# Twelve row slots, zero products in the gaps of three openings, and two reordered first steps in a fused feed-forward, attention, feed-forward block

## The chip, the core and the metric

The kernel runs on one core of a Trainium2 chip. Its time is the device time of one execution in microseconds (us), the median of several. Five engines run side by side and meet at semaphores: TensorE (PE in the profile, PEld its weight loads), VectorE (DVE), ScalarE (ACT), GpSimd (POOL), and SyncE (SP), which only issues DMAs here. TensorE works at a granted clock: 1.00 is 2.4 GHz, 0.50 is 1.2 GHz.

## The reference, cut to what matters

```python
x = hidden_states                              # 8 x 256 tokens x 128
x = x + 0.5 * ffn(layernorm(x))
x = x + attention(layernorm(x))
x = x + 0.5 * ffn(layernorm(x))

def ffn(x):                                    # 8 experts, one chosen per token
    p = softmax(x @ Wr + br); top = argmax(p)
    h = gelu(x @ W1[top] + b1[top])            # 128 -> 512
    return (h @ W2[top] + b2[top]) * max(p)    # 512 -> 128

def attention(x):                              # linear attention, 8 heads of 16
    q, k, v, g = rope(x @ Wq.T), rope(x @ Wk.T), x @ Wv.T, x @ Wg.T
    kv, ksum, vsum = einsum('bshd,bshe->bhde', k, v), k.sum(1), v.sum(1)
    o = (q @ kv * scale + vsum) / (q @ ksum * scale + 256)
    return ((o + conv5(v)) * g) @ Wo.T
```

## The kernel before, in words

**Experts.** The 2048 tokens are sorted by their expert into 23 tiles of 128 rows (`NT`). For each tile TensorE does three things: `turn(n)` (L1171) transposes its 128x128 rows into the bank pair 6 and 7; `hidden(n)` (L1183 to L1185) makes the 512 hidden columns of four blocks, each from three float16 products of high and low parts; `project(n)` (L1194, L1196) adds the bias product and four float32 products. Between them ScalarE writes the high part `xh` of the turned tile (L463), VectorE the low part `xl` (L865), ScalarE the activation `act` (L469) and the result `ybuf` (L479, L491). `experts(f)` (L1200) writes out TensorE's order: turn 0, hidden 0, turns 1 and 2, hidden 1, and then in a loop turn i+3, hidden i+2, projection i. Each engine works through its own program in order.

**Weights and rows.** All eight experts' weights stand in `table`; a ring of six copies holds those of a tile, filled by VectorE's two copies (L874, L875) or by a DMA from SP (L314). Tiles from the 16th of the last stage on read the table itself. The rows stand in `ringX`, a ring of `RX` slots. In the first stage POOL gathers them from `rows0` (L392); in the last one SP loads them from `rows1` (L320) once the scatters (L418) have landed, at row numbers that it reads from `rowtab` (L318). `wait_slot_x` (defined behind `wait_weights`) holds a load until its slot is free: a slot last used in the first stage when that tile is turned, a slot of the last stage when that tile's rows have been scattered to `out` (L424, `placed`), since the eviction reads them too.

**Between the stages.** Results of the first stage go to `sorted_y` (ACT's queue, L483), and POOL gathers them back in token order (L399), 128 tokens at a time. VectorE adds them to `x` (`add_ffn`, L915), takes statistics (L672, L675), and normalizes half of each step (L691), ScalarE the other half (L438). Attention runs in four steps of 512 tokens: TensorE transposes (L1221), ScalarE writes the high part with its row sums (L515), VectorE the low part `xal` (`low_attention`, L972), and then come means (L1304, L1306), keys and values by rows (L1253 to L1255), queries, gates and the convolution (L1261 to L1263), with the rotation on VectorE (L935 to L966).

**Last routing.** While the last attention steps run, VectorE places tokens for the last stage in three groups (`place1`), POOL scatters their rows, and VectorE makes the tables of tiles: five early tiles after two groups (`tables_ready` 2), ten more after all (`tables_ready` 3), eight fixed ones last. In `first_copies(1)` to `fixed_rows()` this work is interleaved by hand with the low parts of the first four tiles.

**Zeros.** `keep_busy(count)` (L1124) issues products of a zero tile, 128x512 float16, into a bank that is not in use. Nobody waits for them, but TensorE works through them in order.

Of the kernel before, what the change touches and what calls it, by code (L numbers as in the profile page):

```python
# [7 lines left out]
P = 128  # L8
# [6 lines left out]
NT = (TOKENS - EXPERTS) // P + EXPERTS  # L15
# [2 lines left out]
EARLY = -(-(3 * TOKENS // 4 - EXPERTS * (P - 1)) // P)  # L18
FIXED = NT - EXPERTS
MID = FIXED - EARLY  # L20
RING, RW, RX, RY = 3, 6, 8, 6
YGROUP = 3
TAPS = 5
EPS = 1e-5
# [76 lines left out]
def program(nc, x_in, w1_in, bias_in, w2_in, wattn_in, lepe_in, taps_in, cf_in, ch_in, sel_in, out):  # L101
    with ExitStack() as ctx:
# [189 lines left out]
        @block.sync  # L292
        def _(sp):
            for c in range(4):
                sp.dma_start(x[:, 4 * c:4 * c + 4, :], x_in[c * STEP:(c + 1) * STEP, :].rearrange("(t p) d -> p t d", p=P)
                             ).then_inc(x_loaded[c], 16)
            for h in range(4):
                own = slice(2 * h, 2 * h + 2)
                sp.dma_start(w1f[:, own, :], w1_in[:, own, :]).then_inc(w1_loaded[h], 16)
            for h in range(4):  # L300
                own = slice(2 * h, 2 * h + 2)
                sp.dma_start(table[:, own, HIDDEN:2 * HIDDEN], w2_in[:, own, :]).then_inc(w2_loaded, 16)
            for c in (1, 2, 3, 0):
                sp.wait_ge(xn_ready[c], 1)
                sp.dma_start(rows0[c * STEP:(c + 1) * STEP, :].rearrange("(t p) d -> p t d", p=P), xn[:, 4 * c:4 * c + 4, :]
                             ).then_inc(rows0_written, 16)

            def load_weights(n):
                if fixed(n) or copied(n):
                    return  # L310
                e = sp.value_load(expert[0:1, n:n + 1], min_val=0, max_val=EXPERTS - 1)
                if n >= RW:
                    sp.wait_ge(y_ready, n - RW + 1)
                sp.dma_start(ring[:, n % RW, :], table[:, bass.ds(e, 1), :]).then_inc(w_landed[n % RW], 16)  # L314

            def load_rows(n):

                r = sp.value_load(rowtab[0:1, n - NT:n - NT + 1], min_val=0, max_val=ROWS1 - P)  # L318
                wait_slot_x(sp, n)
                sp.dma_start(ringX[:, n % RX, :], rows1[bass.ds(r, P), :]).then_inc(x_landed[n % RX], 16)  # L320

            sp.dma_start(cf[:, C_MASK:], cf_in[:, C_MASK:]).then_inc(attn_loaded, 16)
            sp.dma_start(wattn[:], wattn_in).then_inc(attn_loaded, 16)
            sp.dma_start(lepe_b[:], lepe_in).then_inc(attn_loaded, 16)
            sp.dma_start(taps[:], taps_in.to_broadcast([P, TAPS, P])).then_inc(attn_loaded, 16)
            sp.wait_ge(tables_ready, 1)
            sp.wait_ge(w1_low, EXPERTS)
            sp.wait_ge(w2_loaded, 64)
            for n in range(NT):
                load_weights(n)  # L330

            sp.wait_ge(pads_set, 1)
            for t in range(NB // 2, NB):
                sp.wait_ge(back_done[t], 16)
            flat = padrow[:].rearrange("p k w -> p (k w)")
            for c in range(4):
                sp.dma_start(rows1[0:PADBASE, :].rearrange("(e c p k) w -> c p e (k w)", e=EXPERTS, c=4, k=PADROWS)[c],
                             flat[:, None, :].to_broadcast([P, EXPERTS, PADROWS * PAY])).then_inc(cleared, 16)
            sp.dma_start(rows1[PADBASE:ROWS1, :].rearrange("(b p k) w -> p b (k w)", p=P, k=PADROWS),
                         flat[:, None, :].to_broadcast([P, 2, PADROWS * PAY])).then_inc(cleared, 16)  # L340

            sp.wait_ge(tables_ready, 2)
            for i in range(EARLY):
                load_weights(NT + i)
            for g, count in enumerate((8, 4)):
                sp.wait_ge(scattered[g], 16 * count)
            for i in range(EARLY):
                load_rows(NT + i)
            sp.wait_ge(tables_ready, 3)
            sp.wait_ge(scattered[2], 16 * 4)  # L350
            for i in range(EARLY, NT):
                if i == FIXED:
                    sp.wait_ge(fixed_ready, 1)
                load_rows(NT + i)
            for s in range(RY):
                sp.wait_ge(placed[s], 16 * len(range(s, NT, RY)))

# [71 lines left out]
        def _(sc):  # L429
            def deviations(u):  # L430
                sc.wait_ge(stats_ready, u + 1)
                nc.scalar.activation(std[u][:], mv[u][:, :, 1], ACT.Sqrt, bias=eps[:]).then_inc(std_ready, 1)
# [78 lines left out]
            def norm_attention(a):  # L511

                sc.wait_ge(att_turned, a + 1)
                for b in range(2):
                    last = nc.scalar.activation(xah[a][:, b, TAPS // 2:TAPS // 2 + SEQ], bank[5][:, b * SEQ:(b + 1) * SEQ], ACT.Copy,  # L515
                                                accum_out=xsum[a][:, b:b + 1])
                last.then_inc(xah_ready, 1)
# [36 lines left out]
            def means(a):  # L554

                sc.wait_ge(means_ready, a + 1)
                if a > 1:
                    sc.wait_ge(gated_ready, a - 1)
                nc.scalar.activation(vneg[:, a % 2, :, :], bank[0][:, 0:2 * P].rearrange("p (b d) -> p b d", b=2), ACT.Copy,
                                     scale=-1.0 / SEQ)  # L560
                nc.scalar.activation(vbias[:, a % 2, :], bank[0][:, 2 * P:2 * P + 2], ACT.Identity, scale=WSCALE / SEQ,
                                     bias=lepe64[:]).then_inc(means_copied, 1)
# [46 lines left out]

            experts(0, first_norms)  # L610
            norm_attention(0)
            deviations(U_ATT + 1)
            means(0)
            normalize_attention(1)
            values(0)
            norm_attention(1)
# [40 lines left out]
        def _(v):  # L657
# [251 lines left out]
                if f == 1:  # L909
                    add_rows(NT - 1)  # L910

            def add_ffn(t0):
                for t in range(t0, t0 + 4):
                    v.wait_ge(back_done[t], 16)
                    last = nc.vector.scalar_tensor_tensor(out=x[:, t, :], in0=yback[:, t, :], scalar=coef[:, t:t + 1],  # L915
                                                          in1=x[:, t, :], op0=ALU.mult, op1=ALU.add)
                link(last)

            def arrive(a):

                add_ffn(4 * a)
                stats(U_ATT + a)

            def norm_attention(a):

                scales(U_ATT + a, 1)
                normalize(U_ATT + a, 1, (4 * a, 4 * a + 1), lambda t: xn[:, t, :]).then_inc(att_xn[0], 1)
# [40 lines left out]
            def low_attention(a):  # L968

                v.wait_ge(xah_ready, a + 1)  # L970
                own = slice(TAPS // 2, TAPS // 2 + SEQ)
                nc.vector.tensor_tensor(xal[a][:, :, own], two(bank[5][:]), xah[a][:, :, own], ALU.subtract).then_inc(xaT_ready, 1)  # L972
# [76 lines left out]
            v.wait_ge(rows0_written, 64)  # L1049
            arrive(0)  # L1050
            norm_attention(0)
            arrive(1)
            low_attention(0)
            norm_attention(1)
            v.wait_ge(attn_loaded, 64)
            rope_k(0)
# [61 lines left out]

        @block.tensor
        def _(pe):  # L1120
            def keep_busy(count):

                for _ in range(count):
                    nc.tensor.matmul(bank[4][:], warm[:, 0:P], warm[:], start=True, stop=True)  # L1124

            def raw_turn(k, t0, b):

# [36 lines left out]
            def turn(n):  # L1164
                if n < NT:
                    pe.wait_ge(x_gathered[n % RX], 16 * (n // RX + 1))
                else:
                    pe.wait_ge(x_landed[n % RX], 16 * ((n - NT) // RX + 1))
                if n >= 2:
                    pe.wait_ge(xl_ready, n - 1)  # L1170
                nc.tensor.transpose(bank[6 + n % 2][:, 0:P], ringX[:, n % RX, 1:D + 1], ident).then_inc(tile_turned, 1)  # L1171
# [28 lines left out]
            def experts(f):  # L1200
                n0 = f * NT
                turn(n0)
                hidden(n0)
                turn(n0 + 1)
                turn(n0 + 2)
                hidden(n0 + 1)
                for i in range(NT):
                    if i + 3 < NT:
                        turn(n0 + i + 3)
                    if i + 2 < NT:  # L1210
                        hidden(n0 + i + 2)
                    project(n0 + i)

            def norm_attention(a):

# [175 lines left out]
            for e in range(EXPERTS):  # L1391
# [2 lines left out]
                w1_remainder(e)  # L1394
                if e + 2 < EXPERTS:
                    w1_basis(e + 2)
            keep_busy(8)
            pe.wait_ge(tables_ready, 1)
            pe.wait_ge(w1_low, EXPERTS)
            experts(0)  # L1400
            norm_attention(0)
            means(0)
            keys(0)
            values_by_rows(0)
            queries(0)
# [96 lines left out]
```

## Time and profile before

| what | us |
|---|---|
| three runs | 213.26, 214.81, 215.24; median 214.81 |
| the profiled execution | 213.58 |
| its span, from the first to the last instruction | 211.8 |
| TensorE busy | 179.2 (85%), mean granted clock 0.921 |
| VectorE, ScalarE, GpSimd busy | 128.4, 107.2, 90.3 |

Times in the profile count from the start of the span. The first expert stage runs from about 29 to 76 us, attention to about 147, the last expert stage to 202, and the last scatters and waits to 211.8. The page has the busy shares in 40 slices of 5.3 us; a digit is in tenths. The chain of waits follows the last instruction back through what released each step. A busy span of TensorE includes the tail of the pipeline, so that starts of consecutive instructions, not their durations, tell its pace.

### The profile page before, as it was taken

What the parts mean: (1) busy time and instruction counts of PE and PEld (TensorE: products, weight loads), DVE (VectorE), ACT (ScalarE), POOL (GpSimd) and SP (SyncE); (2) the same over time, 40 slices, a digit from 0 to 9 for tenths busy, and PEclk for the clock granted to TensorE, in tenths of its full rate; (3) what the DMA queues carried; (4) which work ended last, traced back from release to release, by engine and by line L of the source; (5) the groups of instructions that cost most, each with busy time, mean ns of one, the idle gap of its engine ahead of it and who ended that gap; (6) DMA issues with size and microseconds to landing.
All of it is one profiled execution on the core that took longest, in us unless ns stands there. A gap on an engine that the chain in (4) does not pass through costs nothing.

```text
span 211.8 us, 4808 instructions
## 1 busy us (share of the span) xinstructions
PE 179.2 (85%) x1569; PEld 145.3 (69%) x1569; DVE 128.4 (61%) x481; ACT 107.2 (51%) x260; POOL 90.3 (43%) x129
## 2 busy tenths in 40 slices
PE   7999958999999957998999896965879998898910
PEld 3754428999999946566768693733369988898900
DVE  0979945334242668487999959898676765233210
ACT  3567654455556764112442476476444655565510
POOL 6083077777612756700000001775522656354550
PEclk9999995899999995899999999996767999999995
DMA  6999734477764541269999100112621132221000
GB/s 171 364 394 364 280 136 150 152 208 266 172 255 169 157 111 37 52 215 387 379 378 376 36 0 0 51 53 96 218 55 49 47 85 75 57 54 41 16 22 0
DMA packets 22284, 32.46 MB, mean 153 GB/s; under 512 B 2650, under 2 KB 13022, under 8 KB 22260
## 3 DMA queue, kind: packets, MB, share of 16 engines
q1 hardware_dynamic: 16080, 25.25, 33.7%
q0 software_dynamic: 2496, 4.70, 8.7%
q10 hardware_dynamic: 3684, 2.21, 3.7%
q8 instruction: 13, 0.21, 0.4%
q14 instruction: 11, 0.09, 0.1%
HBM read 11.38 MB, written 14.41 MB: 122 GB/s over the span
## 4 chain that ended last, share of the span: by engine, by line
PE 46%; DVE 19%; DMA 17%; issue 6%; POOL 5%; ACT 2%; SPq 1%; POOLq 1%; ACTq 0%
PE bank L1196 12%; DMA ringX<-rows 5%; DMA out<-ybuf,ringX 5%; POOL w1f L399 3%; DMA x<-x_in 3%; PE bank L1184 3%; PE bank L1183 3%; PE bank L1185 3%; PE bank L1171 2%; PE bank L1124 2%; PE bank L1261 2%; PE bank L1262 2%; PE bank L1263 2%; PE bank L1134 2%; DVE inrow L757 2%
## 5 line engine op out<-in xcount | busy, mean ns | idle before, releaser
L1196 PE MATMUL bank<-ring,act 128*128 128x128 f32 x304 | 43.9, 290 | 0.0
L1196 PEld LDWEIGHTS bank<-ring,act 128*128 128x128 f32 x304 | 38.7, 200 | 0.0
L418 POOL DMA_INDIRECT rows<-pay,pos x16 | 15.5, 971 | 49.6 <-DVE pos L782 45.5
L424 POOL DMA_INDIRECT out<-ybuf,ringX x23 | 24.9, 1083 | 25.3 <-DVE ybuf L881 19.9
L469 ACT ACTIVATE act<-bank 128x512 f32<-128x512 f32 x46 | 27.5, 598 | 12.0 <-PE bank L1185 10.0
L865 DVE TENSOR_TENSOR xl<-bank,xh 128x128 f16<-128x128 f32 x46 | 13.3, 289 | 32.5 <-ACT xh L463 32.2
L1183 PE MATMUL bank<-xh,ring 128*128 128x128 f16 x152 | 30.1, 232 | 1.7 <-DVE xl L865 1.6
L392 POOL DMA_INDIRECT ringX<-rows,idx x23 | 23.0, 1000 | 17.2 <-DVE idx L766 9.1
L1184 PE MATMUL bank<-xl,ring 128*128 128x128 f16 x152 | 30.1, 232 | 0.0
L1185 PE MATMUL bank<-xh,ring 128*128 128x128 f16 x152 | 30.1, 232 | 0.0
L463 ACT CAST xh<-bank 128x128 f16<-128x128 f32 x46 | 12.2, 265 | 30.0 <-PE bank L1171 30.0
L399 POOL DMA_INDIRECT w1f<-sorted_y,pos x16 | 15.6, 978 | 15.0 <-DMA sorted_y<-ybuf 10.7
L874 DVE COPY ring<-table 128x1024 f16 x25 | 11.0, 438 | 15.5 <-issue 14.5
L1171 PE MATMUL bank<-cf,ringX 128*128 128x128 f32 x46 | 13.8, 299 | 6.8 <-DMA ringX<-rows 4.2
L1183 PEld LDWEIGHTS bank<-xh,ring 128*128 128x128 f16 x152 | 15.8, 104 | 2.3 <-issue 1.2
L1184 PEld LDWEIGHTS bank<-xl,ring 128*128 128x128 f16 x152 | 15.9, 105 | 0.6
L1185 PEld LDWEIGHTS bank<-xh,ring 128*128 128x128 f16 x152 | 15.9, 105 | 0.0
L1124 PE MATMUL bank<-warm 128*128 128x512 f16 x43 | 14.6, 479 | 1.3 <-POOL eps L361 1.3
L672 DVE BATCH_NORM_STATS2 bn<-x 128x6 f32<-128x128 f32 x48 | 10.2, 278 | 5.3 <-DMA x<-x_in 5.0
L1171 PEld LDWEIGHTS bank<-cf,ringX 128*128 128x128 f32 x46 | 6.8, 149 | 9.4 <-DMA ringX<-rows 5.2
L491 ACT ACTIVATE ybuf<-bank,ringX 128x128 f32<-128x128 f32 x23 | 10.6, 462 | 1.9 <-PE bank L1196 1.9
L881 DVE SCALAR_TENSOR_TENSOR ybuf<-ringX,ybuf 128x128 f32<-128x128 f32 x23 | 8.1, 352 | 5.0 <-ACT ybuf L491 3.8
(232 smaller groups left out, 415.7 us busy)
## 6 DMA issues: line engine op xcount, KB each, us to landing
rows<-padrow SPq DMA_DIRECT2D x4, 2128.0 KB, 15.9
ring<-table SPq DMA_DIRECT2D x13, 512.0 KB, 3.1
w1f<-w_in SPq DMA_DIRECT2D x4, 512.0 KB, 8.4
table<-w_in SPq DMA_DIRECT2D x4, 512.0 KB, 11.7
ringX<-rows SPq DMA_DIRECT2D x23, 66.5 KB, 1.9
sorted_y<-ybuf ACTq DMA_DIRECT2D x7, 192.0 KB, 3.3
x<-x_in SPq DMA_DIRECT2D x4, 256.0 KB, 5.5
rows<-xn SPq DMA_DIRECT2D x4, 256.0 KB, 5.3
```

What stands on the lines that cost most here:

```text
L392: nc.gpsimd.indirect_dma_start(out=ringX[:, n % RX, 1:D + 1], out_offset=None, in_=rows0, in_offset=bass.IndirectOffsetOnAxis(ap=idx[:, n: ...
L399: nc.gpsimd.indirect_dma_start(out=yback[:, t, :], out_offset=None, in_=sorted_y[0:tiles * P, :], in_offset=bass.IndirectOffsetOnAxis(ap=p ...
L418: nc.gpsimd.indirect_dma_start(out=rows1, out_offset=bass.IndirectOffsetOnAxis(ap=pos1[:, t:t + 1], axis=0), in_=pay[:, t, :], in_offset=N ...
L424: nc.gpsimd.indirect_dma_start(out=out, out_offset=bass.IndirectOffsetOnAxis(ap=ringX[:, n % RX, IDX:IDX + 1].bitcast(U32), axis=0), in_=y ...
L469: nc.scalar.activation(act[:, n % RING, :], bank[n % RING][:], ACT.Gelu, scale=1.0 / WSCALE).then_inc(gelu_ready, 1)
L865: nc.vector.tensor_tensor(xl[:, n % RING, :], bank[6 + n % 2][:, 0:P], xh[:, n % RING, :], ALU.subtract).then_inc(xl_ready, 1)
L1124: nc.tensor.matmul(bank[4][:], warm[:, 0:P], warm[:], start=True, stop=True)
L1171: nc.tensor.transpose(bank[6 + n % 2][:, 0:P], ringX[:, n % RX, 1:D + 1], ident).then_inc(tile_turned, 1)
L1183: nc.tensor.matmul(o, hi, xh[:, r, :], start=True, stop=False)
L1184: nc.tensor.matmul(o, hi, xl[:, r, :], start=False, stop=False)
L1185: last = nc.tensor.matmul(o, lo, xh[:, r, :], start=False, stop=True)
L1196: last = nc.tensor.matmul(o, act[:, n % RING, c * P:(c + 1) * P], weights_of(n)[1][:, c * P:(c + 1) * P], start=False, stop=(c == HC - 1))
```

## The change: what it does

- `RX` goes from 8 to 12.
- SP, last stage: it issues the weight load of the second tile, then waits for the first two groups' scatters, then issues the rows of tiles 0 and 1, whose numbers it has read before that wait, then for each of tiles 2 to 4 the weights and the rows. Ahead of the wait for the third group it reads two row numbers too.
- `keep_busy` takes a bank. Ahead of the first stage 12 products stand instead of 8. In `experts`, 3 stand behind turn 0, in the first stage 4 more behind hidden 0. Behind the first stage 4 stand ahead of `norm_attention(0)`, 4 behind it and 3 behind `means(0)`: 25 more in all.
- `project(n0)` goes ahead of turn 3 and hidden 2.
- Attention's first step: VectorE adds two of the second step's four blocks, then computes `low_attention(0)`, then adds the other two. ScalarE evacuates the means of step 0 before it takes the deviations of step 1.

```diff
-RING, RW, RX, RY = 3, 6, 8, 6
+RING, RW, RX, RY = 3, 6, 12, 6
...
+            def row_of(n):
+                return sp.value_load(rowtab[0:1, n - NT:n - NT + 1], min_val=0, max_val=ROWS1 - P)
+
+            def load_rows(n, r=None):
+
+                if r is None:
+                    r = row_of(n)
                 wait_slot_x(sp, n)
...
             sp.wait_ge(tables_ready, 2)
-            for i in range(EARLY):
-                load_weights(NT + i)
+            ahead = [row_of(NT + i) for i in range(2)]
+            load_weights(NT + 1)
             for g, count in enumerate((8, 4)):
                 sp.wait_ge(scattered[g], 16 * count)
-            for i in range(EARLY):
+            for i in range(2):
+                load_rows(NT + i, ahead[i])
+            for i in range(2, EARLY):
+                load_weights(NT + i)
                 load_rows(NT + i)
             sp.wait_ge(tables_ready, 3)
+            ahead = [row_of(NT + EARLY + i) for i in range(2)]
             sp.wait_ge(scattered[2], 16 * 4)
             for i in range(EARLY, NT):
                 if i == FIXED:
                     sp.wait_ge(fixed_ready, 1)
-                load_rows(NT + i)
+                load_rows(NT + i, ahead[i - EARLY] if i < EARLY + 2 else None)
...
             norm_attention(0)
+            means(0)
             deviations(U_ATT + 1)
-            means(0)
             normalize_attention(1)
...
             norm_attention(0)
-            arrive(1)
+            add_ffn(4, 6)
             low_attention(0)
+            add_ffn(6, 8)
+            stats(U_ATT + 1)
             norm_attention(1)
...
                 n0 = f * NT
                 turn(n0)
+                keep_busy(3)
                 hidden(n0)
+                if f == 0:
+                    keep_busy(4)
                 turn(n0 + 1)
                 turn(n0 + 2)
                 hidden(n0 + 1)
+                project(n0)
                 for i in range(NT):
                     if i + 3 < NT:
                         turn(n0 + i + 3)
                     if i + 2 < NT:
                         hidden(n0 + i + 2)
-                    project(n0 + i)
+                    if i:
+                        project(n0 + i)
...
-            keep_busy(8)
+            keep_busy(12)
             pe.wait_ge(tables_ready, 1)
             pe.wait_ge(w1_low, EXPERTS)
             experts(0)
+            keep_busy(4, 2)
             norm_attention(0)
+            keep_busy(4, 2)
             means(0)
+            keep_busy(3, 2)
             keys(0)
```

## Rows read from the trace of the kernel before

**Rows 1.** The page: TensorE's busy share and its granted clock in 40 slices.

```profile
PE 179.2 (85%) x1569; PEld 145.3 (69%) x1569; DVE 128.4 (61%) x481; ACT 107.2 (51%) x260; POOL 90.3 (43%) x129
...
PEclk9999995899999995899999999996767999999995
```

**Rows 2.** The chain of waits from 143 us on: start, duration in us, what.

```profile
147.89 3.42 PE bank L1124 x8
...
152.98 3.43 DMA ringX<-rows
...
162.60 0.12 PE bank L1171
...
164.56 3.60 DMA out<-ybuf,ringX
...
168.32 1.76 DMA ringX<-rows
...
183.71 0.95 PE bank L1196 x8
...
185.49 0.95 PE bank L1196 x8
...
196.32 0.11 PE bank L1171
```

**Rows 3.** Waits of SP's queue: us in total, times, longest us.

```profile
SPq L320 <- DMA out<-ybuf,ringX: 13.3, 8, 3.5
```

**Rows 4.** Windows: busy us of each engine, granted clock (PEclk), DMA share, GB/s.

```profile
31.73:38.56 6.83, 5.96 (x43) 5.72 (x44) 3.08 (x10) 2.59 (x8) 5.17 (x5) 0.50 0.37 127
...
79.52:86.34 6.82, 5.37 (x34) 3.79 (x33) 4.80 (x17) 2.20 (x6) 4.72 (x5) 0.50 0.15 38
...
144.37:151.19 6.82, 5.16 (x16) 1.81 (x16) 5.08 (x31) 4.08 (x9) 2.82 (x3) 0.50 0.52 194
...
154.61:161.44 6.83, 5.73 (x44) 5.31 (x42) 5.41 (x24) 2.08 (x5) 0.32 (x1) 0.50 0.21 53
```

**Rows 5.** TensorE's timeline, 28 to 41 us: start, us, instruction, [idle before, releaser].

```profile
29.44 0.30 PE L1171 MATMUL bank<-cf,ringX 128*128 128x128 f32 x1 [1.39 <-DMA ringX<-rows,idx]
30.52 0.22 PE L1183 MATMUL bank<-xh,ring 128*128 128x128 f16 x1 [0.77 <-DVE xl L865]
...
32.60 0.47 PE L1171 MATMUL bank<-cf,ringX 128*128 128x128 f32 x1 [1.13 <-DMA ringX<-rows,idx]
```

**Rows 6.** TensorE's timeline, 76 to 91 us.

```profile
77.33 0.63 PE L1221 MATMUL bank<-cf,xn 128*128 128x128 f32 x4 [0.96 <-ACT xn L438]
78.98 0.69 PE L1304 MATMUL bank<-wattn,xsum 128*128 128x128 f32 x4 [1.02 <-ACT xah L515]
...
81.35 0.29 PE L1253 MATMUL bank<-wah,xah 128*128 128x128 f16 x1 [1.46 <-DVE xal L972]
...
89.85 0.71 PE L1304 MATMUL bank<-wattn,xsum 128*128 128x128 f32 x4
```

**Rows 7.** The chain of waits from 30 to 42 us, the second projection.

```profile
39.07 0.95 PE bank L1196 x8
```

**Rows 8.** VectorE's timeline, 76 to 90 us.

```profile
79.05 0.35 DVE L915 SCALAR_TENSOR_TENSOR x<-w1f,coef,x 128x128 f32<-128x128 f32 x1 [0.79 <-DMA w1f<-sorted_y,pos]
...
80.63 0.66 DVE L972 TENSOR_TENSOR xal<-bank,xah 128x512 f16<-128x512 f32 x1
...
82.92 0.69 DVE L935 TENSOR_TENSOR t<-bank,cf 128x512 f32<-128x512 f32 x1 [0.54 <-PE bank L1255]
...
87.91 0.69 DVE L972 TENSOR_TENSOR xal<-bank,xah 128x512 f16<-128x512 f32 x1 [2.91 <-ACT xah L515]
```

**Rows 9.** The timeline of SP's queue, 149 to 153 us.

```profile
149.33 3.99 SPq L320 DMA_DIRECT2D ringX<-rows  x4
```

**Rows 10.** VectorE's timeline, 149 to 164 us: `xl` of the last stage's tiles.

```profile
153.83 0.29 DVE L865 TENSOR_TENSOR xl<-bank,xh 128x128 f16<-128x128 f32 x1 [0.75 <-ACT xh L463]
...
160.78 0.28 DVE L865 TENSOR_TENSOR xl<-bank,xh 128x128 f16<-128x128 f32 x1
```

More of the change, by code:

```diff
@@ L314, in load_weights @@
                 sp.dma_start(ring[:, n % RW, :], table[:, bass.ds(e, 1), :]).then_inc(w_landed[n % RW], 16)
-            def load_rows(n):
-                r = sp.value_load(rowtab[0:1, n - NT:n - NT + 1], min_val=0, max_val=ROWS1 - P)
+            def row_of(n):
[3 more added lines that the diff above has]
+                    r = row_of(n)
                 wait_slot_x(sp, n)
@@ L910, in other_tiles, with add_ffn @@
                     add_rows(NT - 1)
-            def add_ffn(t0):
-                for t in range(t0, t0 + 4):
+            def add_ffn(t0, t1):
+                for t in range(t0, t1):
                     v.wait_ge(back_done[t], 16)
@@ L919, in arrive @@
             def arrive(a):
-                add_ffn(4 * a)
+                add_ffn(4 * a, 4 * a + 4)
                 stats(U_ATT + a)
@@ L1120, in _, with keep_busy @@
         def _(pe):
-            def keep_busy(count):
+            def keep_busy(count, b=4):
                 for _ in range(count):
-                    nc.tensor.matmul(bank[4][:], warm[:, 0:P], warm[:], start=True, stop=True)
+                    nc.tensor.matmul(bank[b][:], warm[:, 0:P], warm[:], start=True, stop=True)
             def raw_turn(k, t0, b):
```

## The prediction, made before the changed kernel ran

> **What bounds the kernel now.** I read the page's busy shares first, then the chain of waits, then the clock by stretches, then the timelines of single engines at the three places where a stage opens. TensorE is busy for 85% of the span, and its clock row has four dips [rows 1]. So nearly everywhere the end is set by TensorE itself, and the time to be had is its idle time and its time at the low clock.
>
> In the last stage an undisturbed tile takes 1.78 us, the distance between two projections at the full clock (183.71 and 185.49) [rows 2]. From the sixth turn at 162.60 to the last at 196.32 lie 33.72 us for 17 tiles, and 17 x 1.78 is 30.3. The chain says where the other 3.4 us went: a scatter of finished rows to `out` takes 3.60 us, after it the load of the next rows into the freed slot takes 1.76, and only then TensorE turns the tile (164.56, 168.32) [rows 2]. SP stood 13.3 us, eight times, on exactly that: its row load waits for the scatter of eight tiles ago [rows 3].
>
> The low clock (granted 0.50, 1.2 GHz) lies in four stretches [rows 4]. Three hold the openings: the first expert stage (31.73 to 38.56), attention (79.52 to 86.34), the second expert stage (154.61 to 161.44). Each comes behind idle TensorE: gaps of 1.39, 0.77 and 1.13 us [rows 5], one of 1.46 ahead of the keys, which ended with VectorE's `xal` [rows 6], and the wait for tile 3's rows at the last (152.98) [rows 2]. The fourth (144.37 to 151.19) is the close of attention, where small VectorE steps set the pace.
>
> **Part 1, twelve slots.** Ring slots go from 8 to 12, so the load of tile i waits for the scatter of tile i-12. A turn runs three tiles ahead of its projection. With eight slots the freed slot has 5 tiles, 8.9 us, for projection, eviction, scatter and load; with twelve it has 9 tiles, 16 us, against about 3.60 + 1.76 us of transfers and some 4 us of engine work and issue. The waits go. Gain 3.4 us, between 2.4 (another wait shows, next late is VectorE's copy of weights) and 3.5. In the first stage no wait on a slot stands on TensorE's path: zero there.
>
> **Part 2, first opening.** Eight zero products become twelve ahead of it; a zero product takes 3.42/8 = 0.43 us at the low clock (147.89) [rows 2], so about 0.22 at the full one, and four more (0.9) fit into the 1.39 us gap. Three more behind turn 0 (0.65) fit into 0.77. Four behind the first hidden products push turn 1 back by that, to about 32.05. From turn to hidden products is 1.08 us (29.44 to 30.52) [rows 5], so the second hidden starts at 33.1. A tile's parts at the full clock are 0.12 for the turn, 0.95 plus 0.06 for the projection, so 0.65 for the hidden products. Then 0.65, projection 0 (now ahead of turn 3, its activation long done) 1.0, and twice 0.77 for turn and hidden: projection 1 starts at 36.3, where it was at 39.07 [rows 7]. That is 2.8; ScalarE, which makes the first activation ahead of the third tile's high part, may hold one step by a tenth or two. I take 2.5, between -0.9 (clock still low, four zeros in the way) and 2.8. The last tiles, their stores, the sort back and attention's inputs all hang on this chain, so the gain is carried.
>
> **Part 3, attention's opening.** VectorE computed `xal` at 80.63, behind the rows that landed at 79.05 and their statistics [rows 8]. Now it comes after two of the four additions, when ScalarE has the high part (79 us), and ends at 79.5. TensorE: four zeros behind the last projection and four behind the transposes lie in gaps of 0.96 and 1.02 us [rows 6]; the three behind the means end near 80.4, and the keys start there, not at 81.35, and at the full clock: 24 row products 1.3 us, 6 wide ones 1.3. The second step's transposes start at 83.1 (their normalization is 0.55 later, since `xal` went ahead), some 3 us earlier than behind keys, values and queries at the low clock. ScalarE's evacuation of the means goes ahead of the deviations, which would now be later; it keeps the queries free. VectorE's rotation of the keys starts at 82.9 as before [rows 8], runs 2.1 us, and then finds the high part ready: its wait of 2.91 us before the second `xal` (87.91) [rows 8] closes, and the means of the second step (89.85) [rows 6] move to about 87.0. Gain 2.8, I take 2.6; between -1 (zeros at the low clock, 11 x 0.43 against gaps of 3.4 in all) and 2.9. The later gathers move with stage one only, and TensorE waits for none of them. What follows is TensorE and VectorE in turn without long waits, so this gain is carried too.
>
> **Part 4, second opening.** Four row loads from 149.33 took SP 3.99 us, 1.2 us each, most of it for reading the row's number [rows 9]. Now two numbers are read ahead of the waits and only one weight load comes first: I estimate the first row load 0.9 us sooner, the second and third more; the other weight load now stands between the third and the fourth. Row 3 landed 3.43 us after its issue at 152.98 and TensorE waited for it [rows 2]. Now projection 0 stands before that turn and fills the time. But VectorE does not move: its low parts of tiles 1 to 4 (four rows, 153.83 the first and 160.78 the last) are spaced by its own copies and tables [rows 10], and the hidden products cannot precede them. Hidden 4 starts at 161.1 and takes 0.65, projection 2 takes 1.0, and turn 6 falls at 162.8, where it stood one tile after turn 5, at 162.60 + 1.78 = 164.4. Gain 1.6 less what the pipeline hides, 1.4; I take 1.3 (if the clock drops all the same 0.4; at worst -0.5, since two more numbers are read before row 5 may be issued). The reads by themselves and the earlier first row: zero, hidden by VectorE.
>
> **Sum.** 3.4 + 2.5 + 2.6 + 1.3 = 9.8 us. The profiled execution took 213.58 (span 211.8 and 1.8 around it), so 203.8. The three timed runs have a median of 214.81; with the profiled one the four average 214.2, 0.6 above it. Predicted: 204.4.
>
> **A rule against it.** The rows say that a low stretch costs up to half its 6.8 us: at 1.2 GHz eight zeros took 3.42 us. The Trainium skill, TensorE: Matmul & The Clock Gate, section "What's actually happening", says that for modelling the cost of the clock's ramp is under 1% of a typical kernel's span. By that rule parts 2 and 3 together with the clock's share of part 4 would bring at most 2.1 us and the time would be about 208. That is the first rival by another road.
>
> **Rivals.** (a) The low clock costs or comes as before in one of the first two openings: the gaps are only bridged, or the waits behind them were the bound. For: gaps of about half a us remain between turn 2 and hidden 1. Against: the clock rose at 151.19 on zeros alone. Time 204.4 + 2.6 = 207.0, chance 0.20; in both, 209.5, chance 0.05.
> (b) The low clock moves into the close of attention, where TensorE has idle gaps of its own (part of 127 to 141 us) and which nothing fills. At most half a stretch, 3.4: 207.8, chance 0.10.
> (c) The slot wait is followed by another one: VectorE's copies give it about 1.75 us a tile while weights are copied, as much as TensorE. If that or a scatter takes the stalls' place, 3.4 is lost: 207.8, chance 0.05.
> (d) Slower: the zeros are in the way. Twenty-five were added; where the data come earlier than the zeros end, and at the low clock, they cost up to 10.7 us, in the openings of stage one and attention above all. Without parts 2 and 3 the sum stands at 209.5 (213.58 - 4.7 + 0.6), so 5.3 us of them on the path bring it to before's 214.8 and 7.5 to 217.0, which is the time of this case. Against: their gaps hold over 6 us [rows 5, 6]. Chance 0.02.
> The forecast keeps 0.58, with its own range 202.0 to 206.0.
>
> **Numbers.** The range reaches down to all upper bounds together (213.58 - 3.5 - 2.8 - 2.9 - 1.4 = 203.0, less 1 for a shorter close) and up over (a), (b) and (c): 202.0 to 209.0; outside lie (a) twice, (d) and the tails, under 0.2. A change under 1% (2.1 us) is one that a measurement of this kernel can't tell from none: faster 0.96, same 0.02, slower 0.02.
>
> **What would show it.** Right: no wait of SP's row loads on a scatter; 1.78 us between projections from the sixth tile to the last; full clock from the start to the close of attention; the second projection at 36.3; VectorE without wait ahead of the second `xal`; turn 6 of the last stage 1.4 us earlier against the first row's scatter wait. Wrong: a low clock row at an opening (part 2 or 3 lost), zeros in the chain of waits with the data already there (d), or VectorE copies in the chain of the last stage (c).

## The result and the profile after

The changed kernel takes 207.53 us in the median of four runs (205.84 to 207.88), before takes 215.03 in the same session (213.26 to 217.02). The ratio is 0.966, with a 95% interval of 0.957 to 0.975: faster by 3.4%. (Ratios here leave out executions over 1.5% above the fastest of their kernel, so for before they go by its quicker ones and can differ from the quotient of the medians.) The profiled execution took 207.88, its span is 206.1: 5.7 us less than the 211.8 of before. The forecast was 204.4, range 202.0 to 209.0.

Since neither kernel's order depends on data, the two spans can be cut at the same instructions and compared piece by piece. The table does it with the starts of TensorE's instructions; a "turn" is the transposing product of an expert tile, counted from 0 in each stage.

| from | to | before | after | forecast of the change |
|---|---|---|---|---|
| start | turn 0, first stage | 29.44 | 31.08 | 0 |
| turn 0 | turn 6 | 12.19 | 9.77 | -2.5 |
| turn 6 | turn 22 | 28.51 | 29.11 | 0 |
| turn 22 | step 0's transposes | 7.18 | 7.18 | 0 |
| step 0's transposes | step 1's means | 12.52 | 9.37 | -2.6 |
| step 1's means | step 3's denominators | 42.90 | 42.90 | 0 |
| step 3's denominators | step 3's output projection | 6.30 | 7.63 | 0, rival (b) up to +3.4 |
| step 3's output projection | turn 6, last stage | 25.16 | 24.91 | -1.3 |
| turn 6 | turn 22 | 31.95 | 28.51 | -3.4 |
| turn 22 | end of span | 15.62 | 15.62 | 0 |

Three pieces are equal to 0.03 us. Of the others, three came close to the forecast, one hardly moved, and three grew that the sum had at zero. First the page: TensorE is busy for 88%, and in the clock row [rows 1] the dips at the first two openings are gone, but one near the front and a broad one ahead of the last stage stand instead.

```profile
PE 181.4 (88%) x1594; PEld 144.1 (70%) x1594; DVE 129.2 (63%) x481; ACT 107.1 (52%) x260; POOL 89.3 (43%) x129
...
PEclk9988999999999999999999999678759999999975
```

The windows of the changed kernel (busy us of each engine, granted clock, DMA share, GB/s) give the same places. The first two rows are the front, the next two the first two openings, now at 1.00 where [rows 4] had 0.50. The last three are low: two in attention's close, and one that ends at 153.87, 4.4 us behind the last stage's turn 0. Before, the answering stretch ended at 151.19, just ahead of its turn 0, and another followed [rows 4].

```profile
7.10:13.93 6.83, 6.83 (x55) 5.97 (x54) 4.79 (x26) 4.25 (x8) 2.80 (x5) 1.00 1.04 399
13.93:17.34 3.41, 3.41 (x5) 1.20 (x6) 3.17 (x11) 0.80 (x3) 3.41 (x8) 0.50 1.05 387
31.08:40.85 9.77, 9.20 (x100) 7.62 (x101) 4.75 (x15) 4.67 (x13) 7.64 (x8) 1.00 0.61 214
77.15:86.52 9.37, 9.07 (x68) 5.71 (x69) 7.24 (x24) 3.88 (x15) 5.26 (x6) 1.00 0.20 52
129.98:133.39 3.41, 3.41 (x16) 2.63 (x15) 1.81 (x11) 1.06 (x2) 2.50 (x4) 0.50 0.13 40
136.81:140.22 3.41, 3.17 (x12) 2.31 (x13) 2.91 (x14) 2.59 (x4) 1.30 (x2) 0.50 0.15 47
147.05:153.87 6.82, 5.32 (x27) 2.85 (x26) 3.13 (x17) 2.56 (x6) 3.91 (x4) 0.50 0.69 228
```

VectorE's timeline at attention's opening answers [rows 8]: `xal` at 78.75 instead of 80.63, and the second `xal` at 84.58 with no idle time in brackets, where 2.91 us stood.

```profile
78.75 0.69 DVE L980 TENSOR_TENSOR xal<-bank,xah 128x512 f16<-128x512 f32 x1 [1.56 <-ACT xah L523]
79.36 0.61 DVE L923 SCALAR_TENSOR_TENSOR x<-w1f,coef,x 128x128 f32<-128x128 f32 x2
...
84.58 0.69 DVE L980 TENSOR_TENSOR xal<-bank,xah 128x512 f16<-128x512 f32 x1
```

In the last stage SP still waits on scatters to `out`, but less (4.7 us, four times, against [rows 3]), and for rows that TensorE needs much later; the chain of waits from turn 6 to TensorE's last work at 196.1 holds TensorE alone, with projections 1.79 us apart (starts 161.17 and 162.96).

```profile
SPq L324 <- DMA out<-ybuf,ringX: 4.7, 4, 1.6
```

```profile
161.17 0.95 PE bank L1206 x8
...
162.96 0.95 PE bank L1206 x8
```

The opening before it is where the forecast fell short. TensorE's timeline from 148 us: turn 0 at 149.44 behind a wait for its row, three zeros at the low clock that take 1.28 us to the hidden products, these again at 0.107 apiece instead of 0.055, and turn 1 at 152.24: 2.80 us behind turn 0. Before it was 1.75. VectorE then waits 1.70 us for the high part of tile 1 (the last row below), where [rows 10] had 0.75.

```profile
149.44 0.45 PE L1181 MATMUL bank<-cf,ringX 128*128 128x128 f32 x1 [0.93 <-DMA ringX<-rows]
149.68 1.48 PE L1134 MATMUL bank<-warm 128*128 128x512 f16 x3
150.96 0.31 PE L1193 MATMUL bank<-xh,ring 128*128 128x128 f16 x1
...
152.24 0.63 PE L1181 MATMUL bank<-cf,ringX 128*128 128x128 f32 x2
```

```profile
153.05 0.29 DVE L873 TENSOR_TENSOR xl<-bank,xh 128x128 f16<-128x128 f32 x1 [1.70 <-ACT xh L471]
```

### The profile page after: what moved, and what is told of

Read it like the earlier page. It is cut to its first block, busy times and chain, and to the rows that moved or that the text cites. A ratio compares the mean times of both kernels' runs of the same rounds, so it can differ in the third digit from the quotient of the medians.

```text
span 206.1 us, 4859 instructions
## 1 busy us (share of the span) xinstructions
PE 181.4 (88%) x1594; PEld 144.1 (70%) x1594; DVE 129.2 (63%) x481; ACT 107.1 (52%) x260; POOL 89.3 (43%) x129
## 3 DMA queue, kind: packets, MB, share of 16 engines
HBM read 11.38 MB, written 14.41 MB: 125 GB/s over the span
## 4 chain that ended last, share of the span: by engine, by line
PE 64%; DVE 16%; DMA 6%; issue 4%; ACT 3%; POOL 2%; SPq 1%; DVEq 1%; POOLq 1%
PE bank L1206 18%; PE bank L1134 5%; PE bank L1193 5%; PE bank L1195 4%; PE bank L1194 4%; DMA ring<-table 3%; PE bank L1370 2%; PE bank L1144 2%; PE bank L1181 2%; PE bank L1276 2%; PE bank L1277 2%; PE bank L1278 2%; PE bank L1139 2%; PE bank L1347 2%; DVE inrow L765 2%
## 5 line engine op out<-in xcount | busy, mean ns | idle before, releaser
L1206 PE MATMUL bank<-ring,act 128*128 128x128 f32 x304 | 42.1, 282 | 0.0
L1206 PEld LDWEIGHTS bank<-ring,act 128*128 128x128 f32 x304 | 36.9, 192 | 0.0
L1193 PE MATMUL bank<-xh,ring 128*128 128x128 f16 x152 | 28.1, 222 | 2.9 <-issue 2.1
L1194 PE MATMUL bank<-xl,ring 128*128 128x128 f16 x152 | 28.1, 222 | 0.0
L1195 PE MATMUL bank<-xh,ring 128*128 128x128 f16 x152 | 28.1, 222 | 0.0
L471 ACT CAST xh<-bank 128x128 f16<-128x128 f32 x46 | 12.2, 266 | 24.5 <-PE bank L1181 24.5
L1134 PE MATMUL bank<-warm 128*128 128x512 f16 x68 | 21.6, 452 | 1.3 <-POOL eps L369 1.3
L882 DVE COPY ring<-table 128x1024 f16 x25 | 11.9, 476 | 15.0 <-issue 13.8
L1193 PEld LDWEIGHTS bank<-xh,ring 128*128 128x128 f16 x152 | 15.1, 99 | 5.4 <-issue 4.0
L1194 PEld LDWEIGHTS bank<-xl,ring 128*128 128x128 f16 x152 | 15.1, 99 | 0.5 <-issue 0.2
L1195 PEld LDWEIGHTS bank<-xh,ring 128*128 128x128 f16 x152 | 15.1, 100 | 0.0
L1181 PE MATMUL bank<-cf,ringX 128*128 128x128 f32 x46 | 12.9, 285 | 1.9 <-DMA ringX<-rows,idx 0.9
L680 DVE BATCH_NORM_STATS2 bn<-x 128x6 f32<-128x128 f32 x48 | 10.2, 276 | 5.4 <-DMA x<-x_in 5.2
L1134 PEld LDWEIGHTS bank<-warm 128*128 128x128 f16 x68 | 7.5, 115 | 7.7 <-issue 2.8
```

The lines of the kernel that those rows point to most:

```text
L1134: nc.tensor.matmul(bank[b][:], warm[:, 0:P], warm[:], start=True, stop=True)
L1193: nc.tensor.matmul(o, hi, xh[:, r, :], start=True, stop=False)
L1194: nc.tensor.matmul(o, hi, xl[:, r, :], start=False, stop=False)
L1195: last = nc.tensor.matmul(o, lo, xh[:, r, :], start=False, stop=True)
L1206: last = nc.tensor.matmul(o, act[:, n % RING, c * P:(c + 1) * P], weights_of(n)[1][:, c * P:(c + 1) * P], start=False, stop=(c == HC - 1))
```

## The experiments

Twelve kernels, three sessions; before ran beside each, with medians of 214.28, 214.90 and 215.16 us. The clock falls at other places from execution to execution, so a median hides what a piece costs. I read each profile by the pieces of the table and note where its clock was low. "Low" below gives those stretches, without the one behind TensorE's last work.

**Slots taken away, slots alone.** The first is the changed kernel, the second the kernel before.

```diff
-RING, RW, RX, RY = 3, 6, 12, 6
+RING, RW, RX, RY = 3, 6, 8, 6
```

```diff
-RING, RW, RX, RY = 3, 6, 8, 6
+RING, RW, RX, RY = 3, 6, 12, 6
```

> The changed kernel with eight row slots again. Theory A (the slots gave 3.4 us, turn 6 to turn 22 of the last stage 28.5 instead of 31.9 us): that stretch is 31.5 to 32.5 us again and the time 3.0 to 3.5 us above the changed kernel's. Theory B (with an earlier opening the scatters follow faster and eight slots hold back more): more than 4 us. Theory C (the slots also slowed the first stage, where POOL now runs four gathers further ahead and a weight transfer took 5.7 us): turn 6 to turn 22 of the first stage falls from 29.1 back to 28.5 us.

> The kernel before with twelve row slots and nothing else. Theory A (the slots are worth 3.4 us by themselves): turn 6 to turn 22 of the last stage 28.5 us instead of 31.9 and the time 3.0 to 3.5 us under before's, a ratio of 0.985. Theory B (they need the earlier row loads of the change): under 2 us. Theory C (a slower weight transfer in the first stage is theirs): turn 6 to turn 22 of the first stage above 28.8 us instead of 28.5.

With eight slots 209.59 us (208.36 to 210.50); turn 6 to turn 22 of the last stage takes 31.94. Slots alone give 212.06 (211.03 to 213.42), 2.2 under before's median, and 28.51 for that piece. SP's wait on scatters with eight slots, behind the full change, is close to what it was before [rows 3]:

```profile
SPq L324 <- DMA out<-ybuf,ringX: 12.8, 7, 4.0
```

So the piece is 31.94 or 31.95 us with eight slots and 28.51 with twelve, in all fourteen profiles of this case: 3.43 us, whatever else is changed. A holds for the piece in both, and misses the time in both: it wanted 3.0 to 3.5 us, and the medians differ by 2.1 (209.59 against 207.53) and 2.2. That is no contradiction to the piece, as the low stretches lay elsewhere: the slots alone had a wide one (148.8 to 162.4) and 13.62 us from turn 0 to turn 6. C was met by its own number in the slots alone, whose first stage's piece took 28.91 instead of 28.51. But with eight slots it stayed at 29.66, so the slots are not what stretches it.

**Zeros of the last stage taken away.**

```diff
                 turn(n0)
-                keep_busy(3)
+                if f == 0:
+                    keep_busy(3)
                 hidden(n0)
```

> The changed kernel without the three zero products behind turn 0 of the last stage. Theory A (they lay on the path at the low clock: 3 x 0.43 us there, turn 1 came 2.80 us behind turn 0 instead of 1.75): turn 1 comes 1.75 us behind turn 0 and turn 0 to turn 6 of the last stage shrinks from 12.5 to about 11.5 us, the time by about 1.0 us (207.5 to 206.5), also where the clock is still low there. Theory B (VectorE's chain of copies and tables sets this opening whatever TensorE does): turn 0 to turn 6 stays at 12.5, no change of time. Theory C (the zeros kept the clock up): a low stretch falls into tiles 1 to 4 and turn 0 to turn 6 grows by up to 2 us.

205.60 us (204.79 to 207.84). But turn 1 is still 2.46 us behind turn 0, and turn 0 to turn 6 takes 12.30, not 11.5; from the output projection to turn 6 it is 24.88 against 24.91. The clock was low from 141.8 to 152.1, over the opening. A mis-sized the zeros: 0.34 us of the distance went with them, the rest is the low clock's. The lower median comes from elsewhere in good part: this profile has its turn 0 of the first stage at 29.05 and its close at 6.31.

**Attention's close filled.** Beside the edit above:

```diff
                 gates(a + 1)
+                if a == 2:
+                    pe.wait_ge(k_used, 4)
+                    keep_busy(7, 2)
                 output(a)
...
             raw_of_step(3)
-            keep_busy(2)
+            keep_busy(6)
             logits_of_group(2)
-            keep_busy(2)
+            keep_busy(8)
```

> The changed kernel without the three zeros of the last stage and with 17 more zero products in the gaps of attention's close: 7 ahead of the third output projection, 4 more behind the last raw transposes, 6 more behind the last logits. Theory A (the close lost 1.3 us to the low clock, which came behind a gap of 1.64 us): the granted clock stays 1.00 from attention's opening to the last logits, denominators of the last step to its output projection take 6.3 us again instead of 7.6, and the time is 1.0 to 2.0 us under that of the kernel without the three zeros. Theory B (the small VectorE steps set this place, the clock costs nothing): no change. Theory C (the zeros now stand in the way of the third output projection and of the ranks): up to 2 us slower.

205.54 us (204.78 to 206.19). The close takes 6.30, the clock stays at 1.00 until 149.7, and turn 0 to turn 6 takes 11.76, with turn 1 1.77 us behind turn 0. The page's clock row has one dip left:

```profile
PEclk9999999999999999999999999999979999999995
```

A holds for the pieces. For the median it does not: 205.54 is 0.06 under 205.60. The profile without the fill was spared too, with 6.31 in the close. Over all profiles the close took 6.30 or 6.31 us in the five with the fill and in five of nine without; 7.62 to 7.67 in three and 9.23 in one, all with a low stretch in it. That the fill prevents it is likely, not shown. Each execution's mean granted clock says more: 0.940 to 0.949 in the four without the fill, 0.960 to 0.978 in the four with it, and 0.956 to 0.980 in all 22 executions of the five kernels that have it. So the fill keeps the clock up somewhere in every execution, and since the times of the two kernels hardly differ, most of the low clock that it takes away must have lain where it cost little.

**Attention's zeros taken away; the old order with the zeros.**

```diff
             experts(0)
-            keep_busy(4, 2)
             norm_attention(0)
-            keep_busy(4, 2)
             means(0)
-            keep_busy(3, 2)
             keys(0)
```

```diff
-            add_ffn(4, 6)
+            arrive(1)
             low_attention(0)
-            add_ffn(6, 8)
-            stats(U_ATT + 1)
...
             norm_attention(0)
-            means(0)
             deviations(U_ATT + 1)
+            means(0)
```

> The changed kernel without the eleven zero products around attention's opening; the new orders of VectorE and ScalarE stay. Measured so far from the transposes of step 0 to the means of step 1: before 12.52 us, changed 9.37. Theory A (most of the 3.15 us is the clock that the zeros keep up): a low stretch begins within the opening and the distance is 11 to 12 us, the time 1.5 to 2.5 us above the changed kernel's. Theory B (the order of VectorE's work gave it, the zeros nothing): at full or low clock it stays under 10 us. Theory C (the zeros are in the way): under 9.2 us.

> The changed kernel with attention's first step in the old order on VectorE and ScalarE, the zeros kept. Theory A (zeros and order each carry a part: the zeros keep the clock up, but the keys wait for the low part that comes 1.1 to 1.8 us later): from the transposes of step 0 to the means of step 1 10.2 to 11.2 us instead of 9.37, the clock full or low by where the wait ahead of the keys falls. Theory B (order gives nothing once the clock is full, as VectorE does the same work up to the rotation): 9.4 us. Theory C (the order is nearly all): over 12 us.

Without the zeros 208.01 us, spread over 204.59 to 211.77; the profiled execution kept the full clock through the opening and took 9.37 us there, as with them. So they save nothing where the clock stays up, and cost nothing. By its own words A fell in that execution and B held. Two of the four runs (209.87 and 211.77) are 5 and 7 us above the lowest; their mean granted clock was lower too (0.931 and 0.932, against 0.955 and 0.967), but whether the low clock lay in this opening, the one profile does not show. The clock stayed up here in all eleven profiles with the zeros, and in one of the three without them (this one; before and the slots alone had it low). That the zeros secure it is likely, not shown, as this one kept it with the new order alone.

With the old order, the zeros and a full clock the piece takes 9.94 (median 206.25, 205.08 to 212.66), between A's 10.2 and B's 9.4. The profile is of the execution that took 212.66; its excess lies mostly in the front, where turn 0 came at 34.78, and not in this piece. The keys wait for VectorE behind the last zeros:

```profile
83.56 0.81 PE L1132 MATMUL bank<-warm 128*128 128x512 f16 x3
85.09 0.23 PE L1266 MATMUL bank<-wah,xah 128*128 128x128 f16 x1 [0.73 <-DVE xal L980]
```

The order is worth 0.57 us, the clock 12.52 - 9.94 = 2.58.

**First opening without its zeros; projection 0 in its old place.** The second stands on the kernel without the last stage's zeros.

```diff
-            keep_busy(12)
+            keep_busy(8)
...
                 turn(n0)
-                keep_busy(3)
+                if f == 1:
+                    keep_busy(3)
                 hidden(n0)
-                if f == 0:
-                    keep_busy(4)
```

```diff
                 hidden(n0 + 1)
-                project(n0)
...
-                    if i:
-                        project(n0 + i)
+                    project(n0 + i)
```

> The changed kernel with eight zeros ahead of the first stage and none in its opening (eleven fewer). Measured so far from turn 0 to turn 6 of the first stage: before 12.19 us, changed 9.77, the slots alone 11.35 with half a low stretch in it. Theory A (zeros keep the clock up): a low stretch falls there and the distance is 11 to 12.2 us. Theory B (projection 0 ahead of turn 3 gives most, the zeros little): under 10.5 us even with the clock low. Theory C (four zeros behind hidden 0 delay turn 1 by 0.9 and cost as much where the clock stays up): 9.0 us at the full clock.

> The changed kernel without the three zeros of the last stage and with projection 0 in its old place in both expert stages. Theory A (projection 0 fills waits in both openings): turn 0 to turn 6 of the first stage 10.3 to 10.9 us instead of 9.77, of the last stage 12.5 to 13.5 at a full clock instead of 11.8. Theory B (only the clock counts): 9.8 and 11.8 us. Theory C (the old place lets hidden 2 start earlier and VectorE's chain of the last stage gains): last stage under 11.5 us.

Without the zeros 208.62 us (206.80 to 209.18) and 12.58 us from turn 0 to turn 6, low from 31.9 to 38.7: all of the first opening's gain is gone, though projection 0 stands early. So at the low clock the early projection shows no gain: before, without it, took 12.19. In the ten profiles that have the zeros and the early projection it is 9.77 every time, and the clock never fell there; in the three without zeros (before, slots alone, this one) it fell every time. A holds, though 12.58 lies above its 11 to 12.2. The page's clock row has the fall in its seventh and eighth slices, as before [rows 1]:

```profile
PEclk9999995799999999999999999978597999999995
```

With the old place of the projection the piece is 10.05 at the full clock: 0.28 us, B is nearly right. That kernel's 208.47 (207.79 to 210.29) and its 12.86 in the last opening come with low stretches over the whole close and opening (130.1 to 143.8, 147.2 to 160.8), so they say nothing of the projection's place there.

**Three tries at what the sum had not held.** All stand on the kernel with the filled close.

```diff
-            return n == 0 or n % 2 == 1 or n >= NT + EARLY
+            return n == 0 or n % 2 == 1 or RW <= n < NT or n >= NT + EARLY
```

```diff
             w1_basis(0)
-            w1_basis(1)
             ranks(0, NB, hot0)
+            w1_basis(1)
```

```diff
-            ahead = [row_of(NT + i) for i in range(2)]
-            load_weights(NT + 1)
+            for i in range(EARLY):
+                load_weights(NT + i)
...
-            for i in range(2):
-                load_rows(NT + i, ahead[i])
-            for i in range(2, EARLY):
-                load_weights(NT + i)
+            for i in range(EARLY):
                 load_rows(NT + i)
```

(The first goes with the counts of copies and landings, the third with the two reads ahead of the third group.)

> The kernel with the filled close, and in the first stage from tile 6 on VectorE copies every tile's weights, where SP's DMA brought every second one. Measured from turn 6 to turn 22 of the first stage: 28.51 to 29.88 us in ten profiles, with gaps of 0.2 to 0.9 us wherever a weight transfer took over 5 us. Theory A (these transfers, asked for only once the ring slot is free, are the whole of it): 28.5 us, no gap. Theory B (VectorE can't copy for each tile at TensorE's pace of 1.78 us): over 29.5 us. Theory C (something else stops TensorE there): gaps of the same size remain.

> The kernel with the filled close, and in the front part the ranks' products ahead of the second weights' basis product. Turn 0 of the first stage stood at 29.0 to 29.9 us in seven profiles and at 31.1, 31.2 and 34.8 in those three in which the clock fell between 11.7 and 14 us. Theory A (at the low clock the two basis products stand 3.9 us in front of the ranks): in an execution with the clock low there turn 0 comes at 30 or earlier; without it at 29.0 to 29.9 as before. Theory B (everything in the front is slower at the low clock): 31 to 35 in such an execution whatever the order. Theory C (the basis products are late now and hold up the tables): 1 us later in all.

> The kernel with the filled close, and SP in the order of the kernel before: both weight loads first, each row number read right ahead of its load. Measured with the new order from turn 0 to turn 6 of the last stage 11.76 us, from the third output projection to turn 0 12.57. Theory A (VectorE's chain covers SP's reading): turn 0 to turn 6 stays within 0.3 us of 11.8, and turn 0 up to 0.9 us later, half or more of it then hidden by VectorE. Theory B (the earlier rows are what let projection 0 and turn 3 go early): turn 0 to turn 6 over 12.5 us. Theory C (the second weight load late, between rows 2 and 3, cost something): under 11.5 us.

Copies by VectorE: 205.05 us (203.64 to 205.82). The piece took 29.09 in its profile, with one tile 0.59 us longer than the others. The chain of waits shows a copy's release, not a transfer, ahead of it: VectorE's second copy of a tile stands with 2.26 us, where such a copy takes 0.42.

```profile
58.23 0.09 DVE ring L882
58.57 2.26 DVE ring L883
```

In the changed kernel the same kind of gap followed a weight transfer of 5.71 us (median 3.4):

```profile
58.95 5.71 DMA ring<-table
```

So the transfers are one cause (A in the changed kernel) and not the whole (C here); what stretched the piece in this profile I leave open.

Ranks first: 205.31 us (205.12 to 207.21). Its clock fell at 14.9, and turn 0 came at 29.98, against 31.1 to 34.8 in the profiles without this edit that have a fall there. TensorE's timeline has the ranks ahead of the second basis product, and behind a wait for VectorE instead of behind TensorE:

```profile
15.22 0.39 PE L1153 MATMUL bank<-hot,ch 128*128 128x128 f16 x1 [1.43 <-DVE hot L717]
15.65 1.89 PE L1164 MATMUL bank<-w1f,cf 128*128 128x512 f32 x2
```

Turn 0 at 29.98 is within A's 30, but the fall came 1 us later here than in most. The run below has this edit with the fall at 13.9, as the changed kernel had it, and its turn 0 at 30.48: 0.6 us earlier than 31.08, and past A's 30. So A's mechanism holds, and its size is open.

SP's old order: 204.95 us (203.67 to 206.59). Turn 0 to turn 6 took 11.38, which by its number is C's. But turn 0 itself is later, and from the output projection to turn 6 it is 24.05 against 24.33. Two other profiles with the new order (copies by VectorE, and the run below) have 24.02 and 23.99 there. So C is not borne out: the reordering on SP neither gains nor costs at turn 6, as VectorE's chain covers it.

**Together** (fill, copies by VectorE, ranks first, no zeros in the last stage):

> Filled close, copies by VectorE in the first stage and the ranks' products first, together. Theory A (each takes its own loss away): first stage's turn 6 to turn 22 28.5 us, close 6.3, last stage's opening 11.8, median 204.0 to 205.0, under the changed kernel's 207.5 by 1.2% or more, and a smaller spread. Theory B (the clock's falls at other places keep the median where it is): 205.5 or more. Theory C (copies or the late basis product cost on every execution): over 206.5.

204.59 us in the median of six, 204.15 to 205.57; ratio to before 0.964 (0.956 to 0.973). Turn 0 at 30.48 with the clock low from 13.9 to 17.3; then 9.77, 28.51, 9.36, 6.31, 11.76, 28.51, and full clock to the end of TensorE's work. A. It is 2.9 us under the changed kernel's median, from another session with an equal before (215.16 and 215.03), and its runs lie within 1.4 us. The two ranges of runs do not overlap, so it is likely the faster of the two, though they never ran side by side. It beats before: all its runs lie under the lowest of before's eleven, 210.54.

## Why the prediction was right and where it was not

**Slots.** Forecast 3.4 from 17 tiles at 1.78, measured 3.43 over the 16 tiles from turn 6 on, with the rest of the change and without it. (The seventeenth, from turn 5 to turn 6, belongs to the opening.) The term was right, and so was its reason. That no wait of SP on a scatter would be left was not: four are, 4.7 us in all, and none of them reaches TensorE.

**First opening.** Forecast 2.5, measured 2.42; the second projection came 2.42 us earlier behind turn 0, where 2.8 was worked out. By the experiments the clock carries nearly all of it: zeros and full clock give 12.58 to 9.77, the projection's place only 0.28 at the full clock and no gain at the low one.

**Attention's opening.** Forecast 2.6, upper bound 2.9, measured 3.15. The step named, VectorE's wait of 2.91 us before the second `xal`, closed. Mis-sized were small terms: the rotation began 5.43 us behind step 0's transposes where before it was 5.59, it took 2.00 us to the second `xal` where I had 2.1, and I had taken 0.2 off the 2.8 worked out. The split is 2.58 for the clock and 0.57 for the order, and how much of the clock's part is the zeros' doing is not shown.

**Second opening.** The failed step: forecast 1.3, measured 0.25. I took the clock as full behind turn 0 and the three zeros as lying in VectorE's wait. The low stretch of the close reached 4.4 us into the stage, so the zeros and hidden 0 took twice their time and delayed turn 1 by 1.05 us, on which VectorE's low part of tile 1, and the whole chain behind it, waits. In five profiles with hardly any low clock over the first tile (eight slots, filled close, copies by VectorE, old SP order, together) the piece from the output projection to turn 6 takes 24.0 to 24.4, a gain of 0.8 to 1.2. Before had a low stretch there itself (154.61 to 161.44) [rows 4], so how much of this gain is the clock's and how much the early projection's stays open. I had 0.4 for the case with a low clock, and that was nearer.

**Outside the sum.** Rival (b), the low clock in the close, came in this execution and cost 1.33 us; I gave it 0.10, and it stood in four of the nine profiles without the fill. One of these is the slots alone (7.62), which has no added zeros and no new order: so "moves" is not shown, and a low stretch can come there without the change's doing. The front cost 1.64: the clock was low from 13.93 to 17.34, the basis products ahead of the ranks took twice their time, and POOL's first gather moved by that (28.25 instead of 26.60). The change does not touch this part. The first stage's tiles cost 0.60, nearly all of it by one late weight transfer. The three make 3.6 us; with the 1.0 of the second opening, less the 0.5 more from attention, they are the 4.1 by which 9.8 exceeds 5.7.

**The rule against it.** The first two openings together brought 5.6 us, nearly all by the clock. The Trainium skill (TensorE: Matmul & The Clock Gate, "What's actually happening") would leave at most 1% of the span for it, by my estimate 2.1 us. The measurement decides: this kernel pays the low clock anew at each opening in which it falls: 2.81 us in the first (12.58 against 9.77) and 2.58 in attention's (12.52 against 9.94).

**What the range rested on.** 207.5 was inside because the range took in the low clock of the rivals; the forecast's own case assumed the full clock wherever zeros stand, and that assumption failed at the last opening and in the close. The forecast was 3.1 us too low, and its own range without the rivals, 202.0 to 206.0, was missed. That 207.5 stands near the 207.8 of rival (b) is luck: (b) itself cost 1.33 us and not 3.4, and the rest came from the front, a weight transfer and the second opening.

## To carry to other kernels

Cut the trace at the same instructions in both kernels before asking why a median moved: here the steady pieces repeat within 0.03 us, while the runs of one kernel spread over 1.4 to 7.6 us. Zero products in a gap paid here where the clock fell without them, and cost nothing in attention's opening while the clock was up; placed where the clock is already low, they are twice as long, and three of them kept turn 1 back by 0.34 us. Read how many slots a ring needs off the time from the last use to the next load, in tiles. Eight were too few and twelve enough here; nothing between was tried.

## What I had not expected of the hardware

**The clock fell while TensorE had no gap.** In the changed kernel the profile has TensorE busy for all of 7.10 to 13.93 (with ends that are modelled, so short pauses between products don't show), and the granted clock goes to 0.50 at 13.93. What it ran before were float32 transposes and products with 8 columns (the logits), with few zeros between.

```profile
10.96 0.63 PE L1139 MATMUL bank<-cf,x 128*128 128x128 f32 x4
11.44 0.81 PE L1134 MATMUL bank<-warm 128*128 128x512 f16 x3
12.08 1.85 PE L1144 MATMUL bank<-wrc,xrT 128*128 128x8 f32 x16
13.79 1.93 PE L1164 MATMUL bank<-w1f,cf 128*128 128x512 f32 x2
```

Six of the fourteen profiles have such a fall between 11.7 and 14.9 us; in one it lasted until 22.0 and turn 0 came at 34.78. Which of the two brings the fall, or whether it is something else, no run here tells apart.

**How exactly the pieces repeat.** Step 1's means to step 3's denominators took 42.88 to 42.91 us in all fourteen profiles, and the last 16 turns 28.51 in all twelve with twelve slots. The pieces that did vary between profiles are the front, the first stage's tiles, the openings and the close. Before's runs spread over 7 us (210.19 to 217.40 over 29 runs), and the time goes with the mean granted clock: it was 0.938 and 0.949 in the two quickest, and 0.904 in the slowest. In which piece it fell, one profile can't tell.
